# A four-layer graph network: the second attention layer without its destination gather, and the dense third layer split over both attention stages

### Which function is being tuned?

```python
def _gat_layer(x, W, a_src, a_dst, b, src, dst, heads, out_c):
    n = x.shape[0]
    h = (x @ W).reshape(n, heads, out_c)
    alpha_s = jnp.einsum('nhc,hc->nh', h, a_src)
    alpha_d = jnp.einsum('nhc,hc->nh', h, a_dst)
    e = jax.nn.leaky_relu(alpha_s[src] + alpha_d[dst], NEG_SLOPE)
    m = jax.ops.segment_max(e, dst, num_segments=n)
    ex = jnp.exp(e - m[dst])
    denom = jax.ops.segment_sum(ex, dst, num_segments=n)
    alpha = ex / denom[dst]
    out = jax.ops.segment_sum(alpha[:, :, None] * h[src], dst, num_segments=n)
    return out.reshape(n, heads * out_c) + b
...
src = jnp.concatenate([edge_index[0], loop])
dst = jnp.concatenate([edge_index[1], loop])
h = _gat_layer(x, W1, att_src1, att_dst1, b1, src, dst, HEADS, HID)
h = jax.nn.elu(h)
out = _gat_layer(h, W2, att_src2, att_dst2, b2, src, dst, 1, OUT)
...
h = h @ W_pre + b_pre
agg = jax.ops.segment_sum(h[src], dst, num_segments=N_NODES)
h_new = jax.nn.relu(jax.nn.relu(agg @ W1 + b1) @ W2 + b2)
return layer_norm(h + h_new, gamma, beta)
```

### What does the change do?

In the second attention stage only source rows are gathered (196 gathers instead of 392). The rows in the order of destinations come from `gat_rows`, which now stores its result in edge order to `HD` as well, and keeps the two attention terms of each row in SBUF (`own_terms`). Such a row is right only at the last edge of each destination, marked by the new column `RF`; at the others the terms are set to -1e30 and spread over the destination's edges as two more rows of the segmented maximum (L = 3H). In `gat2_stream` the own part is taken at the last edge only, so it is added to the weighed source rows ahead of the sum over the destination.

`Dense2` is cut into two ranges of node groups: 72 in `att1`, 26 in `att2`. A new loop, `side_by_side`, orders the two kinds of work on VectorE and ScalarE: per round 8 edge groups with 12 (or 4) node groups, interleaved inside the hardware loop and one kind after the other outside of it.

```diff
@@ -280,7 +280,8 @@
         def sb(name, shape, dt=F32):
             return ctx.enter_context(nc.sbuf_tensor(name, shape, dt))
 
-        self.colf = sb("colf", [P, 4, EDGE_TILES])
+        self.colf = sb("colf", [P, 5, EDGE_TILES])
+        self.own_terms = sb("own_terms", [P, EDGE_TILES, 2])
         self.coli = sb("coli", [P, 10, EDGE_TILES], I32)
         self.joins = sb("joins", [HALF_T, 2, 2, EDGE_TILES])
         self.ident = sb("identity", [P, P])
...
@@ -382,7 +383,8 @@
                  dve.tensor_copy(arr[:, 8, :], key[:, 1, :]),
                  dve.tensor_scalar(arr[:, 9, :], bits[:, 2, 1, :], float(N_HYPER - 1), None, ALU.min),
                  dve.scalar_tensor_tensor(arr[:, 10, :], key[:, 2, :], -SKIP, rep[:, 1, :], ALU.add, ALU.mult),
-                 dve.tensor_copy(arr[:, 11, :], key[:, 2, :]))
+                 dve.tensor_copy(arr[:, 11, :], key[:, 2, :]),
+                 dve.tensor_copy(arr[:, 13, :], rep[:, 0, :]))
             step(dve.scalar_tensor_tensor(arr[:, 6, :], key[:, 1, :], -SKIP, tmp[:, 0, :], ALU.add, ALU.mult))
             step(*[dve.tensor_scalar(arr[:, a, :], arr[:, a, :], SKIP, None, ALU.add) for a in (5, 6, 10, 12)])
             marks["arr"] = n
...
@@ -667,6 +670,34 @@
         at(q)
 
 
+def side_by_side(eng, last, steps, per, last_b, steps_b, per_b):
+
+    lead = max([-(-n // per) for n, _ in steps] + [0])
+    lead_b = max([-(-n // per_b) for n, _ in steps_b] + [0])
+
+    def at(r):
+        for base, k, end, run in ((r * per, per, last, steps), (r * per_b, per_b, last_b, steps_b)):
+            for g0 in range(base, base + k):
+                for n, step in run:
+                    if 0 <= g0 + n < end:
+                        step((g0 + n) // SLOTS, (g0 + n) % SLOTS)
+
+    for r in range(-max(lead, lead_b), 0):
+        at(r)
+    whole = min((last - max([n for n, _ in steps] + [0])) // per, (last_b - max([n for n, _ in steps_b] + [0])) // per_b)
+    with eng.Fori(0, whole) as i:
+        taken = 0
+        for j in range(per):
+            for n, step in steps:
+                step(i * (per // SLOTS) + (j + n) // SLOTS, (j + n) % SLOTS)
+            while taken < (j + 1) * per_b // per:
+                for n, step in steps_b:
+                    step(i * (per_b // SLOTS) + (taken + n) // SLOTS, (taken + n) % SLOTS)
+                taken += 1
+    for r in range(whole, max(-(-last // per), -(-last_b // per_b))):
+        at(r)
+
+
 def in_pairs(last, *steps):
 
     def run(i, s):
@@ -1801,8 +1832,10 @@
 class Dense2:
 
 
-    def __init__(self, f, T, S, out):
-        self.T, self.S, self.out = T, S, out
+    def __init__(self, f, T, S, out, first, groups, per, per_b):
+        part = slice(first * U * P, (first + groups) * U * P)
+        self.X2, self.X3, self.out, self.S = T["X2"][part, :], T["X3"][part, :], out[part, :], S
+        self.groups, self.per, self.per_b = groups, per, per_b
         self.x, self.xb, self.z, self.x3, self.w, self.o = (
             f.sb(f"d2_{n}", [P, SLOTS, U, C]) for n in ("x", "xb", "z", "x3", "w", "o"))
...
@@ -1956,8 +1990,15 @@
 
         @block.sync
         def _(sp):
-            r.prime(sp, (hidden, relued, clipped, exped, elu_ready, product, safe, inverted, normed))
-            r.load(sp, [(rows, groups_of(T["RAW260"]))])
+            r.prime(sp, (hidden, relued, clipped, exped, elu_ready, product, safe, inverted, normed, termed))
+            r.prime_kept(sp)
+
+            def keep(i, s):
+                q = i * SLOTS + s
+                sp.wait_ge(r.ready, done(q))
+                sp.dma_start(groups_of(T["HD"])[q], res[:, s, :, 0:C]).then_inc(r.kept[s], 16)
+
+            pipelined(sp, r.iters, [(0, keep), (8, r.load_step(sp, [(rows, groups_of(T["RAW260"]))]))])
             r.finish(sp)
 
...
@@ -2042,6 +2083,7 @@
             def take_product(i, s):
                 q = i * SLOTS + s
                 dve.wait_ge(product, done(q))
+                dve.wait_ge(termed, free(q))
                 r.out_free(dve, i, s)
                 dve.tensor_tensor(res[:, s], ps_o[:, :, 0:H2W], S.b2h[:].unsqueeze(1).to_broadcast([P, U, H2W]),
...
@@ -2073,13 +2115,20 @@
                 act.activation(neg[:, s].rearrange("p c r -> p (c r)"),
                                neg[:, s].rearrange("p c r -> p (c r)"), ACT.Exp).then_inc(exped, 1)
 
+            def take_terms(i, s):
+                q = i * SLOTS + s
+                act.wait_ge(r.ready, done(q))
+                act.activation(S.own_terms[:, bass.ds(q * U, U), :], res[:, s, :, C:C + 2], ACT.Copy
+                               ).then_inc(termed, 1)
+
             pipelined(act, r.iters, [
                 (3, positive),
                 (3, exponent),
+                (0, take_terms),
             ])
 
...
@@ -2090,22 +2139,24 @@
     ET, HT = EDGE_TILES, HALF_T
     tw = table.shape[1]
     with Phase(nc, name) as f:
+        L = 3 * H if whole else H
+        ways = 1 if whole else 2
         got = f.sb("got", [P, SLOTS, 2, U, tw])
         terms = f.sb("terms", [P, 2, 2 * H, ET])
         keys = f.sb("keys", [HT, 2, P])
...
+        most = f.sb("most", [P, L, ET])
         t1 = f.sb("t1", [P, H, ET])
         t2 = f.sb("t2", [P, H, ET])
         going = f.sb("going", [HT, 2, 2, P])
...
         loaded, stage, turned, turned_back, sent, fetched, exps, carried = (
             f.sem(n) for n in ("loaded", "stage", "turned", "turned_back", "sent", "fetched", "exps", "carried"))
         gathered, stored = f.sems("gathered"), f.sems("stored")
-        primed = prime_stores(f, stored, 2, S.ident_dram)
-        norm = norm(f) if norm else None
+        primed = prime_stores(f, stored, ways, S.ident_dram)
+        norm = norm(f)
         block = f.block()
         iters = EDGE_GROUPS
         marks = {}
@@ -2134,8 +2185,8 @@
             for q in range(EDGE_GROUPS):
                 s = q % SLOTS
                 pool.wait_ge(copied, free(q))
...
-                pool.wait_ge(stored[s], (q // SLOTS + 1) * 32)
-                for k, col in enumerate((SRC, DST)):
+                pool.wait_ge(stored[s], (q // SLOTS + 1) * (16 * ways))
+                for k, col in enumerate((SRC, DST)[0:ways]):
                     for t in range(q * U, q * U + U):
                         gather(pool, got[:, s, k, t % U, :], table, S.coli[:, col, t:t + 1]
                                ).then_inc(gathered[s], 16)
@@ -2143,13 +2194,13 @@
         @block.vector
         def _(dve):
             def take_terms(i, s):
-                dve.wait_ge(gathered[s], (i + 1) * (16 * 2 * U))
-                for k in range(2):
+                dve.wait_ge(gathered[s], (i + 1) * (16 * ways * U))
+                for k in range(ways):
                     t = dve.tensor_copy(terms[:, k, :, bass.ds((i * SLOTS + s) * U, U)],
                                         got[:, s, k, :, C:C + 2 * H].rearrange("p u k -> p k u"))
                 t.then_inc(copied, 1)
 
-            pipelined(dve, iters, [(0, take_terms)], norm.vector_steps(dve) if norm else ())
+            side_by_side(dve, iters, [(0, take_terms)], norm.per, norm.groups, norm.vector_steps(dve), norm.per_b)
             n = 0
 
             def step(*ins):
@@ -2164,6 +2215,15 @@
 
             dve.wait_ge(loaded, 16 * 6)
             if whole:
+                step(dve.tensor_scalar(t2[:], S.colf[:, RF, :].unsqueeze(1).to_broadcast([P, H, ET]), -NEG, NEG,
+                                       ALU.mult, ALU.add))
+                step(*[dve.tensor_tensor(terms[:, 1, k * H:(k + 1) * H, :], S.own_terms[:, :, k:k + 1]
+                                         .rearrange("p t k -> p k t"),
+                                         S.colf[:, RF, :].unsqueeze(1).to_broadcast([P, H, ET]), ALU.mult)
+                       for k in range(2)])
+                step(*[dve.tensor_tensor(terms[:, 1, k * H:(k + 1) * H, :], terms[:, 1, k * H:(k + 1) * H, :], t2[:],
+                                         ALU.add) for k in range(2)])
+                marks["own"] = n
                 step(dve.tensor_tensor(going[:, :, 0, :], keys[:], prv[:], ALU.is_equal),
                      dve.tensor_tensor(going[:, :, 1, :], keys[:], keys[:, :, 0:1].to_broadcast([HT, 2, P]),
                                        ALU.is_equal),
...
@@ -2215,10 +2275,13 @@
                 return dve.scalar_tensor_tensor(x, y, SLOPE, y, ALU.mult, ALU.max)
 
             src_s, dst_s, dst_d = terms[:, 0, 0:H, :], terms[:, 1, 0:H, :], terms[:, 1, H:2 * H, :]
-            step(dve.tensor_tensor(most[:], most[:], dst_s, ALU.max))
-            step(dve.tensor_tensor(most[:], most[:], dst_d, ALU.add), dve.tensor_tensor(t1[:], src_s, dst_d, ALU.add),
+            if whole:
+                dst_s, dst_d = most[:, H:2 * H, :], most[:, 2 * H:3 * H, :]
+            high = most[:, 0:H, :]
+            step(dve.tensor_tensor(high, high, dst_s, ALU.max))
+            step(dve.tensor_tensor(high, high, dst_d, ALU.add), dve.tensor_tensor(t1[:], src_s, dst_d, ALU.add),
```

(108 more changed lines are left out.)

32 lines of the change are left out of this document (13 added, 19 removed).

### What did one profiled run look like?

The page is one execution under the profiler, slowest core; times in us unless marked ns, Lnnn a source line. Parts: engine busy times, 40 slices in busy tenths (PEclk is TensorE's granted clock), DMA queues, the critical chain, the costliest instruction groups (busy, mean ns, idle before and its releaser), DMA issues. The chain is left out here.

```text
span 6668.4 us, 77234 instructions
## 1 busy us (share of the span) xinstructions
PE 3267.6 (49%) x14018; PEld 2417.5 (36%) x14018; DVE 3342.1 (50%) x9136; ACT 2377.5 (36%) x7764; POOL 4309.8 (65%) x4201
## 2 busy tenths in 40 slices
PE   1146613573373333329986663987300033764765
PEld 0134312342342332227764442866300032443333
DVE  7454424441174123329977876769400285654544
ACT  0144213321131012227758883324100053654443
POOL 0275745476665757777517874757777477777777
PEclk9755555685555555559997776988655556776776
DMA  0595379624543972217777775974444495433432
GB/s 12 122 257 144 93 142 192 134 84 121 133 117 88 131 118 73 71 57 216 221 200 217 234 221 146 299 229 129 95 106 106 104 295 164 123 107 106 138 112 87
DMA packets 1420161, 957.69 MB, mean 144 GB/s; under 512 B 171594, under 2 KB 1309289, under 8 KB 1419899
## 3 DMA queue, kind: packets, MB, share of 16 engines
q1 hardware_dynamic: 972682, 555.57, 31.1%
q0 software_dynamic: 136656, 232.62, 16.1%
q10 hardware_dynamic: 310688, 168.22, 8.5%
HBM read 549.60 MB, written 457.15 MB: 151 GB/s over the span
## 5 line engine op out<-in xcount | busy, mean ns | idle before, releaser
L124 POOL DMA_INDIRECT att_got<-X1A,coli x392 | 461.6, 1177 | 324.0 <-DMA att_spare<-in_ident 188.7
L124 POOL DMA_INDIRECT n_sum_v<-EW,coli x392 | 387.9, 989 | 323.7 <-issue 113.0
L531 PE MATMUL n_sum_acc<-n_sum_v,n_sum_same 128*128 128x129 f32 x784 | 198.2, 435 | 605.8 <-DMA n_sum_v<-EW,coli 279.8
L124 POOL DMA_INDIRECT att_got<-H,coli x392 | 369.9, 944 | 130.0 <-issue 119.2
L124 POOL DMA_INDIRECT e_sum_v<-in_x,coli x196 | 192.6, 983 | 347.4 <-SPq L482 288.0
L531 PEld LDWEIGHTS n_sum_acc<-n_sum_v,n_sum_same 128*128 128x128 f32 x784 | 173.2, 326 | 630.8 <-issue 444.2
L1863 PE MATMUL att_d_ps_z<-Wzg,att_d_x_t 128*128 128x256 f32 x784 | 288.4, 532 | 210.9 <-DVE att_d_z L1906 121.3
L531 PE MATMUL e_sum_acc<-e_sum_v,e_sum_same 128*128 128x129 f32 x784 | 196.5, 434 | 352.7 <-issue 127.6
L531 PEld LDWEIGHTS e_sum_acc<-e_sum_v,e_sum_same 128*128 128x128 f32 x784 | 173.1, 326 | 377.4 <-issue 361.0
L1863 PEld LDWEIGHTS att_d_ps_z<-Wzg,att_d_x_t 128*128 128x128 f32 x784 | 199.1, 266 | 273.4 <-ACT att_d_x_t L1873 106.3
L2148 DVE COPY att_terms<-att_got 128x8 f32 (+2 forms) x196 | 30.4, 184 | 534.1 <-DMA att_got<-H,coli 503.9
(11 more groups left out here) (454 smaller groups left out, 11974.6 us busy)
## 6 DMA issues: line engine op xcount, KB each, us to landing
X1A<-dense_rows SPq DMA_DIRECT2D x98, 272.0 KB
H<-dense_res SPq DMA_DIRECT2D x98, 264.0 KB
RAW<-gat1sum_sums ACTq DMA_DIRECT2D x49, 520.0 KB
gat1rows_rows<-RAW SPq DMA_DIRECT2D x49, 520.0 KB
RAW<-e_sum_sums ACTq DMA_DIRECT2D x98, 258.0 KB
RAW<-n_sum_sums ACTq DMA_DIRECT2D x98, 258.0 KB
e_sum_krow<-keys SPq DMA_DIRECT2D x98, 256.0 KB
n_sum_krow<-keys SPq DMA_DIRECT2D x98, 256.0 KB
```

What stands on the lines that cost most here:

```text
L124: return pool.indirect_dma_start(out, None, table, bass.IndirectOffsetOnAxis(ap=index, axis=0))
L531: m = pe.matmul(self.acc[s % 2][:, u, 0:self.w], self.same[:, s, u, :], self.v[:, s, u, :], start=True, stop=True)
```

### How fast was the old version?

| what | value |
| --- | --- |
| time, median of 3 runs | 6667.92 us (6666.88 to 6669.92) |
| the profiled execution: time, span | 6670.2 us, 6668.4 us |
| PE (matmul) busy | 3267.6 us, 49% |
| VectorE busy | 3342.1 us, 50% |
| ScalarE busy | 2377.5 us, 36% |
| GpSimd busy | 4309.8 us, 65% |
| DMA | 957.69 MB, mean 144 GB/s |
| PE clock granted, mean | 0.668 |

### Faster or slower?

New time over old: 0.9758, so faster.

The kernel now takes 6507.93 us (median of 4, 6494.76 to 6513.71), the kernel before 6668.92 us in the same comparison (6666.88 to 6672.59). The ratio is 0.9758, with a 95% interval of 0.9743 to 0.9774: 161 us less. The profiled executions have spans of 6511.9 us and, before, 6668.4 us.

The account below looks back on a forecast made before the run. Both attention stages were taken as bound by GpSimd's gathers, with stages added up between barriers. 6668 - 164 (second stage) - 3 (first stage) + 4 (row pass and index phase) = 6505 us, range 6465 to 6550.

Parts of the forecast that it names:

- The bound: Second attention stage: bound by GpSimd's gathers, 1.245 us from one to the next; 196 fewer save 244 us.
- The losses in that stage: Second attention stage: 32 us of lost time at the start, 20 us of stretched gathers, 10 us of late dense groups.
- 32 us of waiting: Second attention stage start: VectorE first fills the dense pipeline, only 16 gathers fit the four buffers, about 32 us lost.
- 20 us of longer gathers: Second attention stage: half a dense group beside every four gathers stretches each by some 0.1 us, 20 us.
- 10 us of dense work behind the last gather: Second attention stage end: the last dense groups come behind the last gathers, 10 us.
- The two figures quoted for the 32 us: First stage's first copy of terms 48 us after its first gather; 16 gathers (20 us) fit in the four buffers.
- The wider maximum over three lines: Second attention stage, segmented maximum: three lines instead of one cost about 18 us, eight steps going from 0.57 towards 1.79 us.
- The sum of this stage: Second attention stage: saved gathers less all losses, net -164 us.
- The first attention stage: Gathers end some 40 us sooner with 72 dense groups, but the order outside the hardware loop gives it back: net -3 us.
- The last pass of the layer: Its loads wait for their slot's whole sum, but 2 to 3 rounds of slack remain: about 0 us.
- a rival of 180 us: Last pass becomes latency-bound, 9 us a group instead of 5.3, adding 180 us, making 6690 us; chance of slower 0.03.
- the row pass with its additional store, and the one more index column: The row pass stores more and the index phase turns one more column: together +4 us.

### Why was the prediction right?

The forecast was 6505 us within 6465 to 6550; measured are 6507.93 us. What set it, step by step:

- The bound. The forecast took the second attention stage as bound by the rate at which GpSimd starts its gathers, 1.245 us from one to the next, and so counted 196 gathers left out as 244 us. With the gathers left out and no dense work beside them, the stage took 246.9 us from the first gather to the last copy of terms, for 491.4 us with 392 gathers: 244.5 us less. This is the main cause of the gain: without the split this part alone brought 220 us (ratio 0.9663, 0.9647 to 0.9679). With the split the change brought 161 us, as the losses below take some 80 us back from the 244 us. Against the bytes as the limit speaks that the DMA engines were only 0.45 busy with 392 gathers and 0.47 with 196, at 0.944 us plus 0.30 us for each, and that in the first stage, with DMA 0.78 busy at 228 GB/s, the median gather took the same 0.945 us. The Trainium skill, Perfetto Trace Analysis, section "DMA Instruction — SWDGE (GPSIMD)", says that the profile's time of such an instruction ends when its descriptors are made, not when the data have moved; the trace agrees, as in the kernel before the last gather of the stage ends at 5267.0 us and the copy that needs its data starts at 5269.2 us.
- The losses in that stage. Forecast were 32 us of waiting while VectorE fills the dense pipeline, 20 us of longer gathers and 10 us of dense work behind the last gather. The trace shows 36.4, 18.6 and 8.3 us. The sizes are near, but the wait did not end as the forecast had it, with VectorE: VectorE's first copy was done by 4834.4 us, and GpSimd went on at 4840.4 us, 0.8 us behind the landing of ScalarE's store of the same buffer, which ScalarE had issued only at 4835.8 us as it too fills the dense pipeline first. The two figures quoted for the 32 us, 48 us to the first copy less 20 us of gathers, also give 28. With the copies and stores of this stage put a round ahead of the dense work, the wait was 12.2 us and the stage 16.4 us shorter. With the unrolled rounds interleaved, the last copy came 3.3 us behind the last gather, as against 3.2 us with no dense work in the kernel before, so that the 8.3 us were the order of these rounds.
- The wider maximum over three lines: 18 us forecast, for eight wide steps that go from 0.57 us towards 1.79 us. The last copy and the end of the weights are 57.0 us apart, for 40.9 us before: 16.1 us. The total is near, the reason given for it covers less than half: the eight steps went to 1.38 us and bring 6.5 us. Another 4.2 us are the copying and scanning of six pieces of lines instead of two, 3.7 us the steps from the last wide one to the maximum turned back, and 1.6 us the new steps on the kept terms.
- The sum of this stage, -163.2 us for -164 forecast, is closer than its terms: the wait was forecast 4.4 us too small, the three other losses 1.4 to 1.9 us too large each, and 2.4 us at the start of the next pass were not forecast. That these cancel is luck.
- The first attention stage. The forecast had its gathers end some 40 us sooner and all but 3 us given back, since outside the hardware loop edge groups 40 to 47 come first and the last round of 12 dense node groups after them. The last gather did start 40.5 us sooner after the first (555.4 for 595.9 us), VectorE then worked 45.9 us at dense groups before the last copy, and the stage became only 5.2 us shorter. With these rounds interleaved it took 23.0 us less than in the changed kernel. So the order of the unrolled end gave most of the gain away, not the amount of dense work; the gathers, which then took 13.2 us longer in all, account for about the rest.
- The last pass of the layer: its longer loop from load to sum was forecast to cost nothing, with a rival of 180 us. From its first to its last scatter it takes 259.5 us, for 260.2 us. (The rival's 180 us on top of 6505 us make 6685 us, not the 6690 us stated.)
- What was sized too small: the row pass with its additional store, and the one more index column, together 4 us. The row pass alone grew by 5.1 us (first scatter to the next stage's first gather, 279.8 for 274.7 us), and on the other chip it took 280.5 to 280.8 us in the three kernels with the store and 275.6 us in the one without. The stretch ahead of the first stage is 5.7 us longer in the profiled execution, but with the same index code it differed by up to 10 us between runs (first gather at 3440.4 and at 3450.5 us), and a kernel without the column reached its first gather at 3445.4 us on that same chip. So no cost of the index column shows.

What the forecast did not ask is whether the split is worth making. It is not, in this form. The split alone made the kernel before 33 us slower (ratio 1.0048, 1.0033 to 1.0064), and the change without the split has the ratio 0.9663 where the change has 0.9758; the two stages account for 54.8 us of that. In the second stage the dense work costs 63.7 us, while the first is relieved by 8.9 us, or by 5.2 us if the changed kernel is set against the kernel before. Nor did the interleaved rounds make up for it: with them the kernel took 6430.75 us, for 6414.33 us without the split on the same chip. The interleaved rounds and the edge groups put ahead, both in one kernel, were not run. A stage that leaves VectorE, ScalarE and TensorE idle is not free room for their work if the engine that bounds it waits for them to hand back its buffers, whether by a copy on VectorE or by a store that ScalarE issues.

### What carries over to other kernels?

Work put beside a stage that another engine bounds costs that engine through three doors, each to be read from a trace: the filling of the new pipeline ahead of the steps that free the buffers, copies and stores alike (36.4 us here), instructions of the bounding engine that get longer (18.6 us), and what is left behind its last instruction (8.3 us). Where a loop interleaves two kinds of work, look at the rounds unrolled before and after it: of the 40 us that shorter gathers should have brought here, 35 were lost at such an end, and interleaving it brought 23 back. Where an engine waits for several things, look at when each of them was done: the view named a copy that had been done 6 us before, and the store issued behind it ended the wait. And time a change of two parts with either part alone, since here one part made 220 us and the other took some 55 to 63 of them away.

### What did the runs show of the hardware?

Not all work beside a gather makes it longer, but some instructions of VectorE do. In the second stage of the changed kernel, between 4840 and 5050 us, 98 of 154 gathers overlapped none of the dense steps of VectorE that read two SBUF tiles (lines 1947, 1954, 1962 and 1929); they took 0.944 us on average and none over 0.957 us. The other 56 took 0.33 us more on average, single ones up to 1.95 us. Among these, the 25 that overlapped line 1962 or 1929 took 1.65 us on average, the 31 that met only lines 1947 and 1954 took 0.98 us, at most 1.26 us. One round of the timeline, GpSimd and VectorE together, and two rows of a later round:

```profile
4853.50 1.13 DVE L1939 SCALAR_TENSOR_TENSOR att_d_z<-att_d_ps_z,att_rstd_z,att_d_xb 128x128 f32<-128x128 f32 x4
4853.69 0.94 POOL L124 DMA_INDIRECT att_got<-H,coli  x1 [0.30 <-issue]
4854.54 0.68 DVE L1947 TENSOR_TENSOR att_d_x<-att_d_z,att_rstd 128x512 f32<-128x512 f32 x1
...
4854.94 1.10 POOL L124 DMA_INDIRECT att_got<-H,coli  x1 [0.30 <-issue]
4855.14 1.13 DVE L1954 SCALAR_TENSOR_TENSOR att_d_w<-att_d_z,att_rstd,c 128x128 f32<-128x128 f32 x4
4856.19 0.68 DVE L1962 TENSOR_TENSOR att_d_o<-att_d_w,att_rstd 128x512 f32<-128x512 f32 x1
4856.35 1.95 POOL L124 DMA_INDIRECT att_got<-H,coli  x1 [0.30 <-issue]
4856.79 0.68 DVE L1929 TENSOR_TENSOR att_d_xb<-att_d_x,betac 128x512 f32<-128x512 f32 x1
4858.31 0.17 DVE L2199 COPY att_terms<-att_got 128x8 f32 x1 [0.84 <-DMA att_got<-H,coli]
4858.60 0.94 POOL L124 DMA_INDIRECT att_got<-H,coli  x1 [0.30 <-issue]
...
4909.95 1.14 DVE L1954 SCALAR_TENSOR_TENSOR att_d_w<-att_d_z,att_rstd,c 128x128 f32<-128x128 f32 x4
4909.97 0.94 POOL L124 DMA_INDIRECT att_got<-H,coli  x1 [0.30 <-issue]
```

The gather that starts beside line 1939, which reads PSUM, takes 0.94 us; the one that starts beside line 1962 and goes on beside line 1929 takes 1.95 us. The gather at 4909.97 us has the steps of line 1954 beside it all the time, and takes 0.94 us all the same. The Trainium skill, SBUF — State Buffer, section "SBUF: two separate sides", tells of a pair of SBUF ports that VectorE and GpSimd share as an exclusive lock, and that a VectorE instruction with two SBUF inputs can hold it against a GpSimd operation that reads SBUF, as the gather does for its indices. By the 1.95 us the trace agrees for lines 1962 and 1929; for line 1954, which has two SBUF inputs as well, it does not, by its 0.94 us. No run here took these steps away, so the lock is not shown as the cause, nor what sets the lines apart.
